# Inverse roots of three norms as a power on GpSimd, and GpSimd's share of the hidden rounding

**Trace summary.** How to read it: one execution, slowest core, us unless ns; L and a number is a source line. 1 busy time by engine, 2 the same in 40 slices (tenths; PEclk the granted TensorE clock), 3 DMA queues, 4 the chain that set the end, 5 groups by cost and what they waited for, 6 DMA issues and landing times.

```text
span 192.7 us, 4459 instructions; the slowest of 8 cores (187.0 to 192.7 us)
## 1 busy us (share of the span) xinstructions
PE 169.6 (88%) x1796; PEld 118.0 (61%) x1796; DVE 122.7 (64%) x339; ACT 80.5 (42%) x186; POOL 32.2 (17%) x40
## 2 busy tenths in 40 slices
PE   5986988798997799969999999999989999889553
PEld 2433438566473586847778777978658975664221
DVE  2656843358199996986537626560647919778993
ACT  2052141645255474737823755343123335315312
POOL 2004604440005900250010000000040040000220
PEclk9999996999999999999999999999999999999999
DMA  5999999955810000000694007003502510000001
GB/s 109 212 243 230 283 294 235 244 136 125 269 51 2 0 3 3 0 3 0 225 336 160 1 3 218 3 3 112 109 0 85 112 31 5 0 5 0 0 0 56
DMA packets 14426, 18.84 MB, mean 98 GB/s; under 512 B 5531, under 2 KB 9891, under 8 KB 14406
## 3 DMA queue, kind: packets, MB, share of 16 engines
q1 hardware_dynamic: 14406, 18.56, 36.3%
HBM read 17.17 MB, written 1.32 MB: 96 GB/s over the span
## 4 chain that ended last, share of the span: by engine, by line
PE 48%; DVE 21%; ACT 6%; DMA 5%; issue 4%; SPq 0%; DVEq 0%
PE bank L1262 8%; PE bank L1186 7%; PE bank L1115 6%; PE bank L1132 5%; DMA w_raw<-in_w_fc 5%; PE bank L1148 4%; DVE pr L787 3%; PE bank L1179 3%; PE bank L1099 3%; PE bank L1161 3%; DVE w_amax L813 2%; PE bank L1252 2%; ACT pr L513 2%; PE bank L1291 2%; DVE w_raw L819 2%
## 5 line engine op out<-in xcount | busy, mean ns | idle before, releaser
L1345 PE MATMUL bank<-fcrow,ones 128*128 128x512 bf16 x96 | 23.7, 401 | 2.0 <-POOL fcrow L441 2.0
L1345 PEld LDWEIGHTS bank<-fcrow,ones 128*128 128x128 bf16 x96 | 9.5, 102 | 14.0 <-issue 2.9
L490 ACT ACTIVATE kT<-bank 128x504 f32<-128x504 f32 x16 | 9.5, 592 | 17.3 <-PE bank L1115 17.2
L787 DVE TENSOR_SCALAR pr<-pr,rinv 128x252 f32<-128x252 f32 x32 | 15.8, 537 | 0.6
L513 ACT ACTIVATE pr<-bank,negmax 128x252 f32<-128x252 f32 x32 | 14.6, 465 | 0.0
L429 POOL TENSOR_SCALAR_AFFINE_SELECT ex<-ex 64x1024 f32<-64x1024 f32 x4 | 4.6, 1142 | 55.4 <-DMA ex<-z_scratch 55.3
L497 ACT ACTIVATE v<-bank 128x512 f32<-128x512 f32 (+1 forms) x16 | 9.6, 598 | 9.3 <-PE bank L1132 9.3
L1179 PEld LDWEIGHTS bank<-pT,v 128*64 128x64 f32 x256 | 8.8, 137 | 6.4 <-issue 3.2
L793 DVE COPY oT<-bank 128x128 f32<-128x128 f32 x16 | 4.6, 286 | 12.4 <-PE bank L1179 12.3
L1179 PE MATMUL bank<-pT,v 128*64 128x64 f32 x256 | 10.9, 228 | 1.1 <-ACT pT L519 1.1
L1148 PE MATMUL bank<-kT,qT 64*64 64x256 f32 x128 | 8.8, 388 | 3.2 <-ACT pr L513 2.2
(11 more groups left out here) (165 smaller groups left out, 377.3 us busy)
## 6 DMA issues: line engine op xcount, KB each, us to landing
w_ipa<-in_W_ipa SPq DMA_DIRECT2D x4, 384.0 KB, 13.8
ctx_raw<-in_ctxT SPq DMA_DIRECT2D x2, 512.0 KB, 12.6
a_wk<-in_Wk SPq DMA_DIRECT2D x2, 512.0 KB, 12.4
a_wv<-in_Wv SPq DMA_DIRECT2D x2, 512.0 KB, 13.1
a_wq<-in_Wq SPq DMA_DIRECT2D x2, 512.0 KB, 13.7
a_wo<-in_Wo SPq DMA_DIRECT2D x1, 1024.0 KB, 18.6
w_raw<-in_w_fc SPq DMA_DIRECT2D x1, 1024.0 KB, 9.3
w_raw<-in_w_proj SPq DMA_DIRECT2D x1, 1024.0 KB, 11.4
```

Of the source, the lines that this page charges most:

```text
L787: dve.tensor_scalar(pr[q][:, b, 0:ORG], pr[q][:, b, 0:ORG], rinv[q][:, 0, b:b + 1], None, ALU.mult)
L1345: pe.matmul(spare[:], ones[:], fcrow[:, 0:512], start=True, stop=True)
```

**Timings so far.**

| quantity | before |
|---|---|
| time, median of 3 runs | 195.21 us (193.45 to 218.54) |
| time of the profiled execution | 194.6 us |
| its span on the slowest core (core 5) | 192.7 us |
| spans of the 8 cores | 187.0 to 192.7 us |
| PE busy | 169.6 us (88%) |
| DVE busy | 122.7 us (64%) |
| ACT busy | 80.5 us (42%) |
| POOL busy | 32.2 us (17%) |
| chain that ended last | PE 48%, DVE 21%, ACT 6%, DMA 5%, issue 4% |

**Reference program.**

```python
def _layernorm(x, axis=-1, eps=1e-05):
    m = jnp.mean(x, axis=axis, keepdims=True)
    v = jnp.var(x, axis=axis, keepdims=True)
    return (x - m) / jnp.sqrt(v + eps)

def block_quant(v, m_bits, bk):          # m_bits 3, bk 32
    vb = v.reshape(*lead, K // bk, bk)
    amax = jnp.max(jnp.abs(vb), axis=-1, keepdims=True)
    e = jnp.floor(jnp.log2(jnp.maximum(amax, tiny)))
    scale = jnp.exp2(e - m_bits)
    q = jnp.round(vb / scale) * scale

x = x + _L0_xattn_ref(_layernorm(x), ctx_768, ...)
x = x + _L0_attn_ref(_layernorm(x), ...)
h = lowprec_linear(_layernorm(x), w_fc, b_fc, 3, 32)
x = x + lowprec_linear(gelu(h), w_proj, b_proj, 3, 32)
```

**Modification.**

`b_input(1)`, `c_input(0)` and `c_input(1)` no longer call `bit_root`: GpSimd raises the variance to the power -0.5 in one instruction on 128x1, and VectorE waits for it. In each tile's first hidden half GpSimd makes the addition and the subtraction; VectorE makes the addition for both second halves and the subtraction for the second half of tile 1, GpSimd the one for that of tile 0. The rest is as before.

```diff
+            def inverse_root(n, t):
+
+                pool.wait_ge(S["ln_var"], n)
+                pool.wait_ge(S["minus_half_ready"], 1)
+                pool.tensor_tensor(rstd[:, t:t + 1], var[:, t:t + 1], minus_half[:], ALU.pow).then_inc(S["rstd_ready"], 1)
+
+            def first_half(t):
+
+                pool.wait_ge(S["c2_unit"], 2 * t + 1)
+                part = hidden_by_block(hs[t], 0)
+                pool.tensor_tensor(part, part, hidden_unit(t, 0), ALU.add).then_inc(S["c2_sum_pool"], 1)
+                pool.wait_ge(S["c2_sum_pool"], t + 1)
+
+                wait(pool, S["hq_full"], t)
+                take_rounding_off(pool, t, 0, f"c2_done{t}")
+
+            def second_half():
+
+                pool.wait_ge(S["c2_sum"], 1)
+                take_rounding_off(pool, 0, 1, "c2_done0")
...
             stage_b_zeros()
+            inverse_root(3, 1)
             causal(0)
             causal(1)
-            c_hidden_rounded(0)
-            c_hidden_rounded(1)
+            inverse_root(4, 0)
+            inverse_root(5, 1)
+            first_half(0)
+            second_half()
+            first_half(1)
...
                 variances([t], TILES + t)
-                bit_root(slice(t, t + 1))
+                if t == 0:
+                    bit_root(slice(t, t + 1))
+                else:
+                    dve.wait_ge(S["rstd_ready"], 1)
                 normalise(bxn[:], t).then_inc(S["bxn_ready"], 1)
...
                 variances([t], 2 * TILES + t)
-                bit_root(slice(t, t + 1))
+                dve.wait_ge(S["rstd_ready"], t + 2)
                 normalise(cxn[:], t).then_inc(S["cxn_ready"], 1)
...
-                quantise(hs[t][:, h * 512:(h + 1) * 512], c2_u[t][:, 0, part], c2_u[t][:, 1, part],
-                         ("c2_amax", "c2_mask", "c2_unit", "c2_sum"), q, blocks)
-
-            def c_hidden_rounded(h):
-
-                dve.wait_ge(S["c2_sum"], 2 + h + 1)
-
-                dve.wait_ge(S["hq_full"], h + 1)
-                take_rounding_off(dve, 1, h)
+                units(hs[t][:, h * 512:(h + 1) * 512], c2_u[t][:, 0, part], c2_u[t][:, 1, part], ("c2_amax", "c2_mask", "c2_unit"), q)
+                if h == 1:
+                    by = hidden_by_block(hs[t], 1)
+                    dve.wait_ge(S["c2_unit"], q)
+                    dve.tensor_tensor(by, by, hidden_unit(t, 1), ALU.add).then_inc(S["c2_sum"], 1)
+
+            def c_last_half():
+
+                dve.wait_ge(S["c2_sum"], 2)
+
+                dve.wait_ge(S["hq_full"], 2)
+                take_rounding_off(dve, 1, 1, "c2_done_last")
```

More of the change, by code:

```diff
@@ L107, in build @@
         rstd = sb("rstd", [P, TILES])
+        minus_half = sb("minus_half", [P, 1])
         newton = sb("newton", [P, TILES])
@@ L212, in build @@
             ipa_full ipa_done vipa_in0 vipa_in1
-            ln_stats ln_aggr ln_var ln_step xn_ready xnT_full xnT_done
+            minus_half_ready rstd_ready ln_stats ln_aggr ln_var ln_step xn_ready xnT_full xnT_done
             ctx_hi_ready ctx_lo_ready ctx_split k_full k_done v_full v_done q_full q_done kipa_done
@@ L221, in build @@
             cxn_ready c1_amax c1_mask c1_unit c1_sum c1_done xq_full xq_done fc_full h_done
-            c2_amax c2_mask c2_unit c2_sum c2_done0 c2_done1 hq_full hq_done y_full c_biased y_done stored""".split()
+            c2_amax c2_mask c2_unit c2_sum c2_sum_pool c2_done0 c2_done1 c2_done_last hq_full hq_done y_full c_biased y_done stored""".split()
         S = {n: sem(n) for n in names}
@@ L249, in half_of, with hidden_by_block, hidden_unit, take_rounding_off @@
             return slice(n % GROUPS * HALF, (n % GROUPS + 1) * HALF)
[L251 to L256, removed]
+        def hidden_by_block(tile, h):
+            return tile[:, h * 512:(h + 1) * 512].rearrange("p (n k) -> p n k", k=BLK)
+        def hidden_unit(t, h):
+            blocks = HID // BLK // 2
+            return c2_u[t][:, 1, h * blocks:(h + 1) * blocks].unsqueeze(2).to_broadcast([P, blocks, BLK])
+        def take_rounding_off(eng, t, h, done):
+            eng.tensor_tensor(hidden_by_block(hq, h), hidden_by_block(hs[t], h), hidden_unit(t, h), ALU.subtract).then_inc(S[done], 1)
         block = ctx.enter_context(nc.Block())
@@ L431, in causal @@
                     pool.wait_ge(S["ex_ready"], 2 * t + hh + 1)
-            def c_hidden_rounded(h):
-                pool.wait_ge(S["c2_sum"], h + 1)
-                take_rounding_off(pool, 0, h)
+            def inverse_root(n, t):
[12 more added lines that the diff above has]
+                take_rounding_off(pool, 0, 1, "c2_done0")
             fill = pool.to_reg(NEG)
@@ L441, in _ @@
             pool.memset(fcrow[:], 0.0).then_inc(S["fcrow_zero"], 1)
+            pool.memset(minus_half[:], -0.5).then_inc(S["minus_half_ready"], 1)
             split_ctx(0)
@@ L808, in residual, with units @@
                 dve.bn_stats(stats[:, t, :], X[:, t]).then_inc(S["ln_stats"], 1)
-            def quantise(src, amax, unit, names, n, blocks):
+            def units(src, amax, unit, names, n):
                 by = src.rearrange("p (n k) -> p n k", k=BLK)
@@ L817, in quantise @@
                 dve.tensor_scalar(unit, amax, TINY, ROUND, ALU.max, ALU.mult).then_inc(S[names[2]], 1)
+            def quantise(src, amax, unit, names, n, blocks):
+                units(src, amax, unit, names, n)
+                by = src.rearrange("p (n k) -> p n k", k=BLK)
                 dve.wait_ge(S[names[2]], n)
@@ L1022, in _ @@
             c_hidden(1, 1)
-            c_hidden_rounded(0)
-            c_hidden_rounded(1)
+            c_last_half()
             add_bias("c", 1)
@@ L1370, in c_transpose_hidden @@
             def c_transpose_hidden(t, h):
-                pe.wait_ge(S[f"c2_done{t}"], h + 1)
+                if t == 0:
+                    pe.wait_ge(S["c2_done0"], h + 1)
+                else:
+                    pe.wait_ge(S["c2_done_last" if h else "c2_done1"], 1)
                 pe.wait_ge(S["added"], 3)
```

**Estimate beforehand.** VectorE was taken to set the end in the kernel's last fifth. Savings of 1.3 us (last root) and 0.6 us (rounding) sum to 1.9 us, from 195.21 to 193.3 us, 8 in 10 between 191.4 and 195.4.

**Outcome.** New time over old: 0.9892, so faster.

The changed kernel takes 192.61 us (median of 20 runs, 191.54 to 194.9) against 194.84 us before (median of 20 runs): ratio 0.9892, 95% interval 0.9859 to 0.9925, some 2.1 us or 1.1% faster. The ratio leaves out the slow executions, so it is not quite that of the two medians. Both this time and the 193.3 us that was predicted lie within 2% of the time before.

A forecast was written before the change was run, and what follows sets the result against it.

The forecast's parts named there:

- What bounds the kernel there: Last fifth of the kernel: VectorE sets the end, its chain of waits nearly unbroken from last residual to last rounding pass.
- Only the last root counts: Three inverse roots: only the last norm's lies on the ending path; the other two, in waits for TensorE, give nothing.
- The price of a power: Last norm: one GpSimd power, 0.4 to 0.8 us with hand-overs about 0.2, replaces 2.07 us, saving about 1.3 us.
- A power of 4 us, the way to a slower kernel: All three norms: such a GpSimd power outruns the slack, ending near 199 us; slower by over 2%: 0.06.
- The rounding: Hidden rounding: VectorE loses 1.9 us of passes; held-up masks and units leave 0.1 to 1.9 us, likely 0.6.
- The sum: Whole kernel: 1.3 us from the root plus 0.6 from the rounding, 1.9 us saved, under 1% of the time.

**Why the prediction was right, but for the size of one term.**

The main cause of the gain is the inverse root of the last norm. Ten VectorE instructions on 128x1 filled 2.07 us on the path that ends the kernel; one power on GpSimd with its two hand-overs fills 0.74 us. With this root alone moved, the stretch from the last residual to the last output addition fell from 16.27 to 16.29 us down to 14.95 to 14.97 us on all eight cores, and the time to 0.9944 (0.9901 to 0.9988) of before. The whole change brought that stretch to 14.76 us.

- What bounds the kernel there: the prediction took VectorE as the engine that sets the end from the last residual on. It held; the stretch lost 1.53 us on all eight cores, and the whole time 2.1 us (1.5 to 2.7 by the interval). The 0.6 us between the two is not put down to the change: the slowest core of the traced executions began the stretch 0.50 us sooner (173.33 for 173.83), while the cores of one execution differ there by 5.5 us and more, and one and the same program, the changed kernel with its first two roots back on VectorE, gave 0.9998 of the time before in one set of executions and 0.9874 in another. What makes sets differ stays open.
- Only the last root counts: it held. Around the other two VectorE waited for TensorE, 1.25 and 0.91 us, and now waits 3.41 and 2.17 us. With those two alone moved the stretch fell by 0.07 us, and the time did not fall (1.0052 of before, 1.0007 to 1.0097). The slack at the first was not the same everywhere: where a GpSimd pass lay beside that root, on core 0, the wait left was 0.53 us.
- The price of a power: estimated at 0.4 to 0.8 us with 0.2 for hand-overs, measured 0.55 and 0.19 us. The saving of about 1.3 us came out at 1.33. A power of 4 us, the way to a slower kernel, did not come.
- The rounding: 1.9 us of passes leave VectorE, of which 0.6 was to remain after masks and units are held up. This is the term that was mis-sized: with the rounding alone moved the stretch fell by 0.12 us (16.29 to 16.17). The units were never caught, 0.17 us each time; the masks were, three times, and two had been before, though the prediction counted one (0.60 us at 181.76; the other took 0.53 at 183.92). What the prediction missed are the two additions that stayed on VectorE: each lay beside a GpSimd pass and took 1.42 instead of 0.69 us, 1.46 us for the two. With those passes cut to one block of 32 columns both took 0.69 us again, and the stretch fell by another 2.17 us, to 12.59.
- The sum: 1.9 us predicted, 2.1 measured. That these lie so close is partly luck. The root's 1.3 us came as said, but the rounding gave 0.12 us alone and 0.2 beside the root instead of 0.6, and the 0.6 us outside the stretch, which the prediction did not have, made up for it.

The additions of 1.42 us bear on the section "Who interferes with whom" of the Trainium skill's page "SBUF — State Buffer": a VectorE instruction with two inputs in SBUF contends with a GpSimd instruction that reads SBUF, and whichever comes first holds the shared port to its end. The trace agrees with that rule: both additions ended 0.54 us after the pass beside them, and the maximum over blocks, which the same section counts as never contending on this chip, kept its 0.68 us beside a pass. The page "Perfetto Trace Analysis", section "Optimizing Scalar/DVE Operations", of the Trainium skill draws the consequence that "offloading operations between those two might not help"; of 1.9 us handed over here, 0.12 came back.

**What to carry to other kernels.**

A chain of tiny dependent instructions on the engine that sets the end is worth moving even to a slower engine, if one instruction there replaces ten: ask only whether the chain's end is what the next step waits for, since two of three equal moves here were worth almost nothing. Work moved from VectorE to GpSimd must be priced together with what VectorE does meanwhile: here not only masks of 0.17 us but both additions of two SBUF operands beside a pass waited for its end. And when a change moves some 1%, measure the stretch that it touches on all cores, since it repeated here within 0.02 us while whole times moved by 1% between sets; then look at what lies behind it too, which took 0.35 us more in some of these kernels.

**What the runs showed of the hardware.**

- GpSimd raises 128x1 to a power in 0.55 to 0.56 us, where a single copy of 128x8 takes it 0.19 to 0.25 us.
- GpSimd begins about 0.14 us after its release when it has idled for 17 us, about 0.08 us when it ran 6 us earlier.
- A subtraction or addition of 128x512 with a unit broadcast over 32 columns takes GpSimd 1.05 us, one of 128x32 takes 0.24 us.
- VectorE's addition of two SBUF operands, 0.69 us by itself, stands still until the GpSimd pass beside it ends and takes 1.42 us, ending 0.54 us after the pass; a mask of 128x16 takes 0.51 to 0.60 instead of 0.17 us; a maximum over 128x512 keeps its 0.67 to 0.68 us.
- A product of two SBUF tensors of 128x1 takes VectorE 0.91 and 0.99 instead of 0.16 us beside a GpSimd pass; an instruction on 128x1 with one tensor keeps 0.15 us.
- A unit of 128x16 that VectorE began at 179.77, 0.01 us ahead of a GpSimd pass, kept its 0.17 us.
